# A Mamba block and a mixture-of-experts block on one core: skip and scaling moved to ScalarE, decay sums split into bf16 rows, both masks on VectorE, and the q and k bias added by TensorE

**Profiler page.** One profiled execution on the slowest core, in us unless ns is written; L12 is line 12 of the kernel. 1 busy time (PEld: TensorE's weight loads), 2 busy tenths in 40 slices (PEclk: granted clock), 3 DMA queues, 4 the chain that ended last, 5 costly groups with the idle time before them and its releaser, 6 DMA issues. The chain is left out here.

```text
span 1802.5 us, 30714 instructions
## 1 busy us (share of the span) xinstructions
PE 1564.3 (87%) x8509; PEld 1243.8 (69%) x8510; DVE 1339.2 (74%) x2449; ACT 998.9 (55%) x2116; POOL 1328.5 (74%) x1392
## 2 busy tenths in 40 slices
PE   2899989999999999999999999999879962888881
PEld 1677767777777777777777777777668951666661
DVE  2333448888888888888888888888876837377775
ACT  2466555666666666666666666666522111355553
POOL 3354447888888888888888888888875734477764
PEclk9899999999999999999999999999989975999996
DMA  3000100010001100000001100000010030333331
GB/s 107 13 18 19 35 17 25 24 31 30 29 29 34 51 30 29 29 29 29 29 29 41 46 29 29 29 29 29 24 41 24 23 115 22 94 104 122 123 100 43
DMA packets 55740, 78.19 MB, mean 43 GB/s; under 512 B 6477, under 2 KB 48128, under 8 KB 55296
## 3 DMA queue, kind: packets, MB, share of 16 engines
q1 hardware_dynamic: 46496, 50.17, 8.5%
q0 software_dynamic: 9184, 27.28, 4.9%
HBM read 52.00 MB, written 26.35 MB: 43 GB/s over the span
## 5 line engine op out<-in xcount | busy, mean ns | idle before, releaser
L417 POOL TENSOR_TENSOR spread<-qkv,pr 128x2048 f32<-128x2048 f32 x52 | 235.4, 4527 | 9.8 <-POOL pr L1621 9.3
L425 DVE TENSOR_TENSOR em<-em,bc 128x1024 f32<-128x1024 f32 x32 | 130.6, 4082 | 80.4 <-ACT em L805 80.4
L805 ACT ACTIVATE em<-pY,ncum 128x128 f32<-128x128 f32 x512 | 138.8, 382 | 60.8 <-PE pY L514 60.8
L1151 DVE SCALAR_TENSOR_TENSOR pX<-xs,conv_w,pX 128x256 f32<-128x256 f32 x384 | 159.0, 481 | 15.8 <-ACT pX L977 14.6
L1103 DVE TENSOR_TENSOR spread<-qkv 128x2048 f32 (+1 forms) x64 | 152.7, 2386 | 10.8 <-issue 10.8
L1110 DVE TENSOR_REDUCE sc<-spread 128x128 f32<-128x2048 f32 x64 | 146.4, 2288 | 2.2
L525 PE MATMUL pZ<-dtx,em 128*128 128x64 f32 x1024 | 142.5, 262 | 0.0
L514 PEld LDWEIGHTS pY<-upto,da 128*128 128x128 f32 x1024 | 135.5, 192 | 5.0 <-issue 0.3
L514 PE MATMUL pY<-upto,da 128*128 128x128 f32 x1024 | 135.8, 276 | 0.0
L525 PEld LDWEIGHTS pZ<-dtx,em 128*128 128x128 f32 x1024 | 134.9, 192 | 0.0
L499 PE MATMUL pX<-w_in,xnT 128*128 128x512 f32 x256 | 118.6, 607 | 2.5 <-DVE qkv L1145 2.5
(11 more groups left out here) (324 smaller groups left out, 4350.1 us busy)
## 6 DMA issues: line engine op xcount, KB each, us to landing
xa<-in_x SPq DMA_DIRECT2D x32, 256.0 KB, 2.8
xr<-in_x SPq DMA_DIRECT2D x32, 256.0 KB, 3.1
rows_d<-x SPq DMA_DIRECT2D x32, 256.0 KB, 2.2
x1r<-rows_d SPq DMA_DIRECT2D x32, 256.0 KB, 3.1
rows_d<-h SPq DMA_DIRECT2D x32, 256.0 KB, 2.2
qkv<-in_w SPq DMA_DIRECT2D x2, 2048.0 KB, 10.2
w_in<-in_w_in SPq DMA_DIRECT2D x1, 1288.0 KB, 5.7
out<-y,idx POOLq DMA_INDIRECT x71, 2.5
```

Of the source, the lines that this page charges most:

```text
L417: engine.tensor_tensor(into[:, r, :, :].rearrange("p (h d) s -> p h d s", d=AD), vals[:, ring_of(p.unit(B2)), :, :].rearrange("p o (h d) s ...
L425: engine.tensor_tensor(em[:, r, :, :], em[:, r, :, :], bc[:, r, :].unsqueeze(1).to_broadcast([P, NH, P]), ALU.mult).then_inc(m_ok[r], 1)
L805: ins = nc.scalar.activation(em[:, r, hd, :], pY[:, hd // 4, (hd % 4) * P:(hd % 4 + 1) * P], ACT.Exp, bias=ncum[:, r, hd:hd + 1])
L1151: ins = v.scalar_tensor_tensor(xT_v[:, b, :, :], xs[:, b, :, k:k + P], conv_w[:, b, k:k + 1], xT_v[:, b, :, :], ALU.mult, ALU.add)
```

**Starting point.**

| what | value |
|---|---|
| time, median of 3 runs (lowest, highest) | 1801.88 us (1801.76, 1803.28) |
| time of the profiled execution | 1804.24 us |
| its span | 1802.5 us |
| TensorE matmul busy, share of the span | 1564.3 us, 87% |
| TensorE weight load | 1243.8 us, 69% |
| VectorE | 1339.2 us, 74% |
| GpSimd | 1328.5 us, 74% |
| ScalarE | 998.9 us, 55% |
| DMA, mean | 43 GB/s |

**Computes.**

```python
# state-space block, on layernorm(x), rms-normalised to xn
z, x_ssm, Bm, Cm, dt_raw = split(xn @ in_proj_w.T)
xh = silu(conv4(x_ssm) + conv_b)               # 8 heads of 64
dt = softplus(dt_raw + dt_bias)
dA = exp(-exp(A_log) * dt)
h  = h * dA + (dt * xh) * B                    # scan over tokens
y  = (h . C) + D * xh                          # D * xh is the "skip"
x  = x + layernorm(res + (y * silu(z)) @ out_proj_w.T)
# attention over the 8 sequences, 16 heads of 16, on layernorm(x)
q, k, v = split(x @ in_proj_w.T + in_proj_b)
h = layernorm(x + softmax(q k / 4) v @ out_w.T + out_b)
out = layernorm(h + expert[max(top2(h @ router_w.T + router_b))](h))
```

**Change tried.**

- A stage A0 is put ahead: the statistics of the next unit's `xa` are taken one pass earlier (there are eight lags instead of seven).
- Skip: the diagonal products leave `intra`; ScalarE writes d_skip * xh into `y` by head (`skipped`, 16 instructions a pass).
- `inter`: ScalarE scales it by head in PSUM (`grown`, 16 a pass); VectorE adds it to `y`.
- Decay: the sums are also made transposed (`cumT`), split by VectorE into three bf16 parts (five small instructions), and `args` uses bf16 products of 48 rows, with the negative own sum in the same PSUM. Exp is one instruction of 1024 a row instead of eight with a bias.
- B.C stays in PSUM (pV), is made a pass later, and VectorE masks both rows with it; the copy `bc` goes.
- The x projection comes ahead of the B and C projections, in two halves, and the taps start on the first.
- q and k: the bias is added on TensorE by one bf16 product per row (three bf16 parts of it), ScalarE copies q and k out (`values`). The second row's products go to pW and pY instead of pX.

```diff
-MAIN = Schedule([0, 1, 2, 3, 7, 8, 9], UNITS)
-A1, A2, A3, B1, B2, B3, B4 = MAIN.lags
+MAIN = Schedule([0, 1, 2, 3, 4, 8, 9, 10], UNITS)
+A0, A1, A2, A3, B1, B2, B3, B4 = MAIN.lags
...
-        def mask(queue, engine, p, r):
-
-            queue.wait_ge(exp_ok, p.prev(A2, 2, r + 1))
-            queue.wait_ge(bc_sb, p.now(A2))
-            engine.tensor_tensor(em[:, r, :, :], em[:, r, :, :], bc[:, r, :].unsqueeze(1).to_broadcast([P, NH, P]),
-                                 ALU.mult).then_inc(m_ok[r], 1)
...
+            def project_qk(out, r):
+
+                nc.tensor.matmul(out, rows_of_part[:, 0:1].to_broadcast([P, P]), qk_b3[:], start=True, stop=False)
+                for k in range(KC):
+                    mm = nc.tensor.matmul(out, xbT[:, k, r, :], w_qkv[:, k, 0:2 * DM], start=False, stop=(k == KC - 1))
+                return mm
...
             def args(p, r):
 
+                rows = slice(0, PARTS * HEADS)
                 for half_ in range(2):
+                    first = r * NH + 4 * half_
                     nc.tensor.matmul(pY[:, half_, :], ident_h[:], future[:].unsqueeze(1).to_broadcast([P, 4, P]),
                                      start=True, stop=False, skip_group_check=True)
+                    nc.tensor.matmul(pY[:, half_, :], cumT_h[rows, :], less_of[rows, first:first + 4].unsqueeze(2).to_broadcast([PARTS * HEADS, 4, P]),
+                                     start=False, stop=False, skip_group_check=True)
                     for i in range(4):
-                        hd = 4 * half_ + i
-                        mm = nc.tensor.matmul(pY[:, half_, i * P:(i + 1) * P], da[:, r, hd:hd + 1].to_broadcast([P, P]),
-                                              upto[:], start=False, stop=(i == 3), skip_group_check=True)
+                        mm = nc.tensor.matmul(pY[:, half_, i * P:(i + 1) * P], head_of[rows, first + i:first + i + 1].to_broadcast([PARTS * HEADS, P]),
+                                              cumT_h[rows, :], start=False, stop=(i == 3), skip_group_check=True)
                 return mm
...
             def intra(r, out):
                 for b in range(XB):
-                    nc.tensor.matmul(out[:, b * P:(b + 1) * P], xhT[:, b, r, :], skip[:, b, :], start=True, stop=False, skip_group_check=True)
                     for hd in (2 * b, 2 * b + 1):
                         mm = nc.tensor.matmul(out[:, hd * HD:(hd + 1) * HD], em[:, r, hd, :],
-                                              dtx[:, r, hd * HD:(hd + 1) * HD], start=False, stop=True, skip_group_check=True)
+                                              dtx[:, r, hd * HD:(hd + 1) * HD], start=True, stop=True)
                 return mm
...
+                    nc.tensor.matmul(pV[:, CUM:CUM + 16], upto[:], rhs, start=True, stop=True)
+                    nc.tensor.matmul(pV[:, CUM + 16:CUM + 32], ones[:], rhs, start=True, stop=True)
+                    nc.tensor.matmul(pV[0:PARTS * HEADS, CUMT:CUMT + P], da[:, :, :, :].rearrange("p a r h -> p (a r h)"), upto[:],
+                                     start=True, stop=True).then_inc(cum_ps, 1)
...
                 if p.runs(B1):
-                    bank_free(pe, p, (xhT_ok, p.now(A1)), (xh_sb, p.now(A2)), (qkv_sb, p.prev(B1, 2)), (v_sb, p.prev(B1, 2)))
-                    project(pX[:, 0, :], lambda k: xbT[:, k, 1, :], w_qkv, KC, 0, 2 * DM)
-                    project(pX[:, 1, 0:DM], lambda k: xbT[:, k, 1, :], w_qkv, KC, 2 * DM, DM).then_inc(qkv_ps, 1)
+                    bank_free(pe, p, (yin_ok, p.prev(A2, 2, 1)), (cbT_sb, p.now(A1)), (lg_sb, p.now(B4)), (qkv_sb, p.prev(B1, 2)))
+                    project_qk(pW[:, :], 1)
+                    pe.wait_ge(v_sb, p.prev(B1, 2, 1))
+                    project(pY[:, 1, DM:2 * DM], lambda k: xbT[:, k, 1, :], w_qkv, KC, 2 * DM, DM).then_inc(qkv_ps, 1)
...
-                for hd in range(NH):
-                    ins = nc.scalar.activation(em[:, r, hd, :], pY[:, hd // 4, (hd % 4) * P:(hd % 4 + 1) * P], ACT.Exp,
-                                               bias=ncum[:, r, hd:hd + 1])
-                return ins
+                return nc.scalar.activation(em[:, r, :, :].rearrange("p h t -> p (h t)"), pY[:, :, :].rearrange("p a t -> p (a t)"), ACT.Exp)
...
+            def grown(p, r, bank):
+
+                act.wait_ge(inter_ps, p.prev(A2, 2, r + 1))
+                act.wait_ge(ex_ok, p.now(A2))
+                for hd in range(NH):
+                    ins = nc.scalar.activation(bank[:, hd * HD:(hd + 1) * HD], bank[:, hd * HD:(hd + 1) * HD], ACT.Copy, scale=ex[:, 1, r, hd:hd + 1])
+                ins.then_inc(inex_ok, 1)
+
+            def skipped(p, r):
+
+                act.wait_ge(xh_sb, p.now(A2))
+                for hd in range(NH):
+                    ins = nc.scalar.activation(y[:, r, hd * HD:(hd + 1) * HD], xh[:, r, hd * HD:(hd + 1) * HD], ACT.Copy, scale=d_skip[:, hd:hd + 1])
+                ins.then_inc(skip_ok, 1)
+
+            def values(p, r, rows, bank):
 
                 act.wait_ge(qkv_ps, p.prev(B1, 2, r + 1))
+                act.wait_ge(qk_ok, p.prev(B2, 2))
+                copy(qk[:, slot_of(p.unit(B1), r), :].rearrange("p o n -> p (o n)"), rows).then_inc(qkv_sb, 1)
...
+            def mask(p, r):
+
+                dve.wait_ge(exp_ok, p.prev(A2, 2, r + 1))
+                dve.wait_ge(bc_ps, p.now(A2))
+                v.tensor_tensor(em[:, r, :, :], em[:, r, :, :], pV[:, r * P:(r + 1) * P].unsqueeze(1).to_broadcast([P, NH, P]),
+                                ALU.mult).then_inc(m_ok[r], 1)
...
             def between(p, r, bank):
 
-                dve.wait_ge(inter_ps, p.prev(A2, 2, r + 1))
-                dve.wait_ge(ex_ok, p.now(A2))
-                dve.wait_ge(yT_ps, p.now(A3))
-                yr = y[:, r, :].rearrange("p (h d) -> p h d", h=NH)
-                v.tensor_tensor(yr, bank.rearrange("p (h d) -> p h d", h=NH), ex[:, 1, r, :].unsqueeze(2).to_broadcast([P, NH, HD]),
-                                ALU.mult).then_inc(yin_ok, 1)
+                dve.wait_ge(inex_ok, p.prev(A2, 2, r + 1))
+                dve.wait_ge(skip_ok, p.prev(A2, 2, r + 1))
+                v.tensor_tensor(y[:, r, :], bank, y[:, r, :], ALU.add).then_inc(yin_ok, 1)
...
-            def biased(p, r, bank):
-
-                dve.wait_ge(qkv_ps, p.prev(B1, 2, r + 1))
-                for t in range(2):
-                    dve.wait_ge(pv_ok[t], p.prev(B2))
-                v.tensor_tensor(qk[:, slot_of(p.unit(B1), r), :].rearrange("p o n -> p (o n)"), bank[:, 0, :], qkv_b[:, 0:2 * DM], ALU.add).then_inc(qkv_sb, 1)
```

More of the change, by code:

```diff
@@ L52 @@
 NEG = -1.0e30
+CUM = 2 * P
+CUMT = CUM + 32
+PARTS, HEADS = 3, 2 * NH
 class Schedule:
@@ L154, in program @@
         neg_a = sb("neg_a", [P, NH])
+        neg_a3 = neg_a[:].unsqueeze(1).unsqueeze(1).to_broadcast([P, PARTS, 2, NH])
         d_skip = sb("d_skip", [P, NH])
@@ L176, in program @@
         rows_of_part = sb("rows_of_part", [P, EXP], BF16)
+        later = sb("later", [P, 2])
+        head_of, less_of = sb("head_of", [P, HEADS], BF16), sb("less_of", [P, HEADS], BF16)
         o_b3 = sb("o_b3", [P, DM], BF16)
+        qk_b3 = sb("qk_b3", [P, 2 * DM], BF16)
         eb3 = sb("eb3", [P, 2, DM], BF16)
@@ L326, in program @@
         kept_a_ok = sem("kept_a_ok")
-        bc_ps, bc_sb = sem("bc_ps"), sem("bc_sb")
+        bc_ps = sem("bc_ps")
         DECAY = 2
+        parts = sem("parts")
+        SPLIT = 5
+        CONV = TAPS + 1
         z_ps, sz_ok, arg_ps, exp_ok = (sem(n) for n in ("z_ps", "sz_ok", "arg_ps", "exp_ok"))
@@ L339, in program @@
         pv_ok = [sem(f"pv_ok{r}") for r in range(2)]
-        cxT_ps, cxT_sb, ao_ps, mrb_ok, x0b_ok, s2_ok, o_b_ok = (sem(n) for n in ("cxT_ps", "cxT_sb", "ao_ps", "mrb_ok", "x0b_ok", "s2_ok", "o_b_ok"))
+        cxT_ps, cxT_sb, ao_ps, mrb_ok, x0b_ok, s2_ok, o_b_ok, qk_b_ok = (sem(n) for n in ("cxT_ps", "cxT_sb", "ao_ps", "mrb_ok", "x0b_ok", "s2_ok", "o_b_ok", "qk_b_ok"))
         ln_f, s2n_ok, hg_ok, hb_ok = (sem(n) for n in ("ln_f", "s2n_ok", "hg_ok", "hb_ok"))
@@ L453, in body @@
             def body(p):
-                if p.runs(A1) and p.first > A1:
-                    sp.wait_ge(xn_ok, p.prev(A1))
-                    sp.dma_start(xa[:], x_unit(x_v, p.unit(A1))).then_inc(xa_in, 16)
+                if p.runs(B4):
+                    sp.wait_ge(hb_ok, p.now(B4))
+                    sp.dma_start(x_unit(h_v, p.unit(B4)), h[:]).then_inc(h_out, 16)
                 if p.runs(A3):
@@ L465, in body @@
                     sp.dma_start(x1r[:], x_unit(x1_v, p.unit(B3))).then_inc(x1r_in, 16)
+                if p.runs(A0) and p.first > A0:
+                    sp.wait_ge(xn_ok, p.now(A1))
+                    sp.dma_start(xa[:], x_unit(x_v, p.unit(A0))).then_inc(xa_in, 16)
                 if p.runs(A3):
@@ L604, in body @@
                     pe.wait_ge(o_b_ok, 6)
+                if p.first == B1:
+                    pe.wait_ge(qk_b_ok, 5)
                 if p.runs(A2):
```

(168 more changed lines are left out.)

76 lines of the change are left out of this document (15 added, 61 removed).

**After the run.** Faster: a run takes 1.2% less time than it did.

The changed kernel takes 1780.05 us (median; 1779.18 to 1780.92) against 1802.31 us: 0.9876 of the time before, 95% interval 0.9859 to 0.9893. That is faster, but only by 22 us (a little over 1%), and outside the range that was forecast. The span of the profiled execution is 1778.7 us.

The account below looks back on a forecast made before the run. TensorE, busy 192.8 us of 200, was taken to set the pace; 3.2 us off each of 32 passes, some 100 us, less 10 us for new waits, led to 1712 us, 80% between 1665 and 1775.

Parts of the forecast that it names:

- TensorE set the pace: Steady passes: TensorE, busy 192.8 us of 200, sets the pace; what leaves it shortens the pass until another engine limits.
- the arguments of the decay: TensorE: each half of the decay arguments falls from 1.11 to 0.8 us, 1.2 us a pass for four halves.
- the skip products: TensorE: the skip's share of each block, about 0.22 us, goes; eight blocks give 1.8 us a pass.
- the second q, k product's wait for its PSUM bank: TensorE: the second row's 0.92 us wait for pX goes with the move to pW.
- The two bias products: Added on TensorE for q and k: each below 0.38 us; with the transposed sums 0.7 us together.
- the transposed sums: Added on TensorE for the decay: 0.7 us a pass together with the two bias products.
- The net: TensorE's savings less its added products: 3.2 us of a 41 us pass, some 100 us in all.
- I leave 10 us of the gain to new waits: All four engines stand near 33 to 36 us in a 38 us pass; new waits take 10 us of the gain.
- ScalarE's sum: ScalarE's busy time a pass, with narrow scalings and q, k copies added: 33 us instead of 27.
- The other side: In-order ScalarE, with 32 more small instructions, becomes the chain everyone waits for: 42 us a pass, 1835 us; slower given 0.09.
- The masks: VectorE takes both masks, from PSUM; its 4.7 us for one looks like waiting for GpSimd, so VectorE falls slightly.

**Why the prediction was wrong.**

The forecast was 1712 us (1665 to 1775); measured were 1780.05 us against 1802.31.

**The main cause.** In most full passes of the main loop TensorE's work and old waits shrank by 3.0 us, and 3.2 us came back as new waits and a lower clock. The change lengthened ScalarE's program from some 27 to 32 us a pass and, what its description does not name, moved the normalisations of s1 and s2 (the sums of the state-space block and of the attention) from ahead of a Silu to behind it, near the program's end. That closed a ring: the z product on TensorE, then 30.6 us of ScalarE with only 1.6 us of waits in it, from the `sz` that it makes of z to the normalised s1; then three GpSimd additions of 1.27 us each to make x1 and `h`, the block's output; then the transposes of `h` and the next z product on TensorE. TensorE stood idle for 0.83 us ahead of `cx` (the attention's result) and 1.02 us ahead of `h`, one after the other, and in 16 of 22 full passes its granted clock then fell to the lower level (0.63 on average over one 3 us stretch). Moving one ScalarE instruction, the Silu of 1.09 us, behind the two normalisations, with no work taken away, gave 1730.88 us. Keeping both waits but filling them with unused products gave 1753.34 us.

**That TensorE set the pace, and what left it: right.** By start-to-start times of one full pass, the arguments of the decay gave 1.0 us (forecast 1.2), the skip products 1.8 (1.8), the second q, k product's wait for its PSUM bank 1.1 (0.9). The two bias products cost 0.3 and the transposed sums 0.35 us (0.7 together, as forecast), and 0.2 us went to other products. The net was 3.04 us against 3.2 forecast. While the pipeline filled, where the attention's later stages don't yet run, the pass did fall, from 38.8 to 34.5 us; the first nine passes gave 19.3 of the 23.8 us by which the span shrank. The forecast took the 3.2 us 32 times, some 100 us; only 22 passes run at full length, where 3.04 us make 67 us, so even with the 19 us of the filling ones it was some 14 us too much.

**"I leave 10 us of the gain to new waits": the step that failed.** In a full pass the waits for cx and `h` grew by 1.5 us (from 0.49 to 1.68 us between the transposes of cx and those of h, and 0.3 us ahead of cx), and the transposes of `h` and the z product took 1.7 us longer at the lower clock. 1.5 us in 22 full passes and 1.7 us in the 16 with the lower clock are 60 us, not 10. The forecast compared busy sums (ScalarE at 33 of 38 us) and took what is below the pass to be harmless. ScalarE's sum was well put: 159.1 us in 200, or 32 us a pass. But its work is one chain between the z product that starts it and the `h` that TensorE needs next: 30.6 us on ScalarE, 4.1 us on GpSimd and 5.8 us of TensorE, the lower clock's 1.7 us among them, add up to the pass of 40.5 us.

**The other side (a pass of 42 us because everyone waits for ScalarE): right in kind.** The ring stood at 40.5 us with the lower clock, about the old pass of 40.39, and at 38.9 without it. Without the 16 skip scalings on ScalarE (4 us a pass; the skip term left out of the result) the kernel took 1714.47 us, with TensorE's program the same. With q and k copied out by VectorE again, and their bias still on TensorE, it took 1757.83 us: that part of the change cost 22 us as placed.

**The clock: not in the forecast at all.** In the steady loop of the kernel before, the granted clock was 1.00, and the sum took that as given. The passes of the changed kernel in which the clock did not fall take 38.9 us, the others 40.4 to 40.6; filling the waits put every pass at 38.9. With the Silu moved, one wait of 0.84 us was left and the clock stayed up. With q and k copied by VectorE the waits were 0.96 and 0.42 us, and the clock fell in every second pass. The Trainium skill, "TensorE: Matmul & The Clock Gate", Part 1, says that the clock follows how busy TensorE has been, between 1.2 and 2.4 GHz; these runs agree, since work that does nothing but end the idleness brought the clock back.

**The masks: right.** The forecast read VectorE's 4.7 us for the mask of a row as waiting for GpSimd, and expected it to shrink with one operand in PSUM. It takes 1.19 us there. That both operands lay in SBUF was not enough to make it slow: in the first six passes of the kernel before, where the attention's products do not run on GpSimd yet, the same mask took 1.23 us.

```profile
69.40 1.23 DVE L425 TENSOR_TENSOR em<-em,bc 128x1024 f32<-128x1024 f32 x1 [5.03 <-ACT em L805]
```

**What to carry to other kernels.**

When work moves from the busiest engine to one with room, add up the latter's program between what starts it and what others wait for: a sum below the pass says little where that stretch is in a ring. After such a move look first at the end of the loaded engine's program and put there what is needed last; here the order of two steps was worth 49 us, more than twice the gain of the whole change. And a wait on TensorE can cost more than its length: here 1.5 us of new idleness cost 1.7 us more, in most passes, in the products behind it, while a single wait of 0.84 us cost no more than itself.

**What the runs showed of the hardware.**

- The fall of the clock is not the same in every pass with the same waits: with idle times of 0.83 and 1.02 us 16 of 22 full passes showed it and six did not, with 0.96 and 0.42 us exactly every second. It costs 1.7 us each time. A pass with one such idle time alone, of 0.84 us (the Silu moved) or 0.64 us (no skip on ScalarE), never showed it in the steady loop, and neither did the kernel before, whose waits of 0.92 and 0.52 us stand 3.2 us of work apart.
- One of the new small VectorE instructions is dear. The groups of the changed kernel, 400 to 1300 us:

```profile
L1162 DVE SCALAR_TENSOR_TENSOR cumT<-cumT_h,later,cumT 48x128 f32<-48x128 bf16 x22 | 49.8, 2262 | 0.0
...
L1162 DVE SCALAR_TENSOR_TENSOR cumT<-cumT_h,later,pV 48x128 f32<-48x128 bf16 x22 | 6.8, 307 | 0.0
```

The same operation on 48x128 takes 307 ns with one operand in PSUM and 2262 ns with both in SBUF, where it runs beside GpSimd's product for y; their spans end within 0.2 us of each other:

```profile
806.23 2.35 POOL L1701 TENSOR_TENSOR y<-y,sz 128x1024 f32<-128x1024 f32 x1
...
806.39 2.33 DVE L1162 SCALAR_TENSOR_TENSOR cumT<-cumT_h,later,cumT 48x128 f32<-48x128 bf16 x1
```

In the passes that fill the pipeline, where that product is not beside it, the instruction with both operands in SBUF takes 0.34 to 0.72 us. The Trainium skill, "SBUF — State Buffer", section "SBUF: two separate sides", says that a VectorE operation with two SBUF inputs and a GpSimd one that reads SBUF exclude each other: whichever starts first has the port they share for its whole instruction, and the other waits. This pair agrees, and so does the mask (4.74 us beside a GpSimd product of 4.5 us that began first, 1.23 us without it, 1.19 us with an operand in PSUM). It cost VectorE 2 us a pass; whether that lies on the path was not tried.
